# Softmax denominators summed and inverted by row, and a symmetric table half filled by a copy, in a one-core transformer tower

### Which function is being tuned?

```python
# attention
scores = einsum('bqhd,bkhd->bhqk', q, k) / sqrt(d)
probs = softmax(scores, axis=-1)
ctx = einsum('bhqk,bkhd->bqhd', probs, v).reshape(b, s, e)
y = ctx @ Wo.T + bo + emb            # then normalised over the sequence

# recurrence, one 16x16 state for each batch entry and head; k is of unit length
def step(state, inp):
    qt, kt, vt, bt = inp
    kk = kt[..., :, None] * kt[..., None, :]
    bb = bt[..., None, None]
    state = state * (1.0 - bb * kk) + bb * (vt[..., :, None] * kt[..., None, :])
    return state, einsum('bhij,bhj->bhi', state, qt)
```

### What was edited?

In attention, the denominators no longer come from TensorE's product with ones. GpSimd adds the exponentials of each row and head in two steps, 64 to 32 to 16 elements; VectorE sums the 16 that are left and inverts the 16 denominators of a row; ScalarE repeats each inverse 16 times; TensorE transposes the result (two transposes instead of eight products), and ScalarE copies it to SBUF, where VectorE multiplies the context by it. The pipeline becomes four steps of one pair deep instead of three, and each engine has a new order of work.

In the recurrence, beta k k is symmetric in its two indices. VectorE computes the second half of the rows of `xtab` only for the columns 8 to 15; ScalarE fills columns 0 to 7 with a transposed copy from the first half. TensorE expands a unit's factors ahead of its updates, except for the first unit of a pair, where the order stays.

```diff
-            ch.link(nc.vector.tensor_copy(ones_pair[:], row_half[:].unsqueeze(2).broadcast_to([P, 2, D])))
...
-        def turns(eng, work, enter=None):
-
-            for s in range(2):
-                work(0, s, True, s == 1, False)
-            with eng.Fori(1, TURNS) as t:
+        def pairs(t, s, live):
+
+            for back in range(4):
+                yield (t - (back + 1 - s) // 2, (s + back) % 2) if back in live else None
+
+        def turns(work, enter=None):
+
+            for n in range(4):
+                work(*pairs(n // 2, n % 2, range(0, n + 1)))
+            yield
+            for n in range(1, 4):
+                work(*pairs(TURNS + (n - 1) // 2, (n - 1) % 2, range(n, 4)))
+
+        def run(eng, work, enter=None, leave=None):
+
+            prefix = turns(work)
+            next(prefix)
+            with eng.Fori(2, TURNS) as t:
                 if enter:
                     enter(t)
                 for s in range(2):
-                    work(t, s, True, True, True)
-            return [(TURNS, s, False, s == 0, True) for s in range(2)]
+                    work(*pairs(t, s, range(4)))
+            if leave:
+                leave()
+            for _ in prefix:
+                pass
...
+            def logits(i, s):
+                pool.wait_ge(ex_ok[s], START + i)
+                nc.gpsimd.tensor_tensor(logit[s][:], score[:],
+                                        logc[:, bass.ds(2 * i + s, 1)].broadcast_to([P, H, C]), ALU.add)\
+                    .then_inc(sc_ok[s], 1)
+
+            def partial_sums(i, s):
+                p = prob[s][:].rearrange("p (h c) -> p h c", c=C)
+                pool.wait_ge(ex_ok[s], START + i + 1)
+                pool.wait_ge(rd_ok[s], START + i)
+                nc.gpsimd.tensor_tensor(half[s][:], p[:, :, 0:C // 2], p[:, :, C // 2:], ALU.add).then_inc(hf_ok[s], 1)
+                pool.wait_ge(hf_ok[s], START + i + 1)
+                nc.gpsimd.tensor_tensor(quarter[s][:], half[s][:, :, 0:C // 4], half[s][:, :, C // 4:], ALU.add)\
+                    .then_inc(dn_ok[s], 1)
+
+            def work(p0, p1, p2, p3):
+                if p0:
+                    logits(*p0)
+                if p1:
+                    partial_sums(*p1)
+
+            run(nc.gpsimd, work)
...
-            def finish(i, s):
+            def denominators(i, s):
+
+                dve.wait_ge(dn_ok[s], START + i + 1)
+                dve.wait_ge(rr_ok[s], START + i)
+                ch.link(nc.vector.reduce_sum(den[s][:], quarter[s][:], AX.X))
+                nc.vector.reciprocal(rden[s][:], den[s][:]).then_inc(rd_ok[s], 1)
+
+            def normalise(i, s):
 
                 dve.wait_ge(cx_mm[s], START + i + 1)
-                ch.link(nc.vector.reciprocal(rden[s][:], ps_c[s][:, 1].rearrange("p k c -> p (k c)")))
-                nc.vector.tensor_tensor(cx_t[s][:].rearrange("p k c -> p (k c)"),
-                                        ps_c[s][:, 0].rearrange("p k c -> p (k c)"), rden[s][:], ALU.mult)\
-                    .then_inc(cx_ok[s], 1)
+                dve.wait_ge(rs_ok[s], START + i + 1)
+                dve.wait_ge(y_mm[s], START + i)
+                nc.vector.tensor_tensor(cx_t[s][:].rearrange("p k c -> p (k c)"), ps_c[s][:, 0:E],
+                                        r_sp[s][:].rearrange("p k c -> p (k c)"), ALU.mult).then_inc(cx_ok[s], 1)
...
-            def work(t, s, new, old, older):
-                if new:
-                    softmax_input(t, s)
-                if older:
-                    output(t - 1, s)
-                if old:
-                    finish(t - 1 + s, 1 - s)
-
-            rest = turns(nc.vector, work, lambda t: ch.enter(t, 6, 1))
-            ch.leave(TURNS)
-            for w in rest:
-                work(*w)
+            def work(p0, p1, p2, p3):
+                if p0:
+                    softmax_input(*p0)
+                if p2:
+                    normalise(*p2)
+                if p1:
+                    denominators(*p1)
+                if p3:
+                    output(*p3)
+
+            run(nc.vector, work, lambda t: ch.enter(t, 6, 2), lambda: ch.leave(TURNS))
...
+            def repeat_inverse(i, s):
+
+                act.wait_ge(rd_ok[s], START + i + 1)
+                act.wait_ge(rs_mm[s], START + i)
+                nc.scalar.copy(r_rep[s][:], rden[s][:].unsqueeze(2).broadcast_to([P, H, D])).then_inc(rr_ok[s], 1)
+
+            def copy_spread(i, s):
+                act.wait_ge(rs_mm[s], START + i + 1)
+                act.wait_ge(cx_ok[s], START + i)
+                nc.scalar.copy(r_sp[s][:].rearrange("p k c -> p (k c)"), ps_c[s][:, E:2 * E]).then_inc(rs_ok[s], 1)
...
-                for n in range(2):
-                    for g in range(HP):
-                        k, q = divmod(g, HP // KT)
-                        stationary = (ones_pair[:] if n else v_pair[:, g]).rearrange("p s d -> p (s d)")
-                        last = nc.tensor.matmul(ps_c[s][32 * q:32 * q + 32, n, k], stationary, prob_t[s][:, g],
-                                                start=True, stop=True)
+                for g in range(HP):
+                    k, q = divmod(g, HP // KT)
+                    last = nc.tensor.matmul(ps_c[s][32 * q:32 * q + 32, k * P:(k + 1) * P],
+                                            v_pair[:, g].rearrange("p s d -> p (s d)"), prob_t[s][:, g],
+                                            start=True, stop=True)
                 last.then_inc(cx_mm[s], 1)
+
+            def spread(i, s):
+
+                pe.wait_ge(rr_ok[s], START + i + 1)
+                pe.wait_ge(rs_ok[s], START + i)
+                for k in range(KT):
+                    last = nc.tensor.transpose(ps_c[s][:, E + k * P:E + (k + 1) * P],
+                                               r_rep[s][:, k * GB:(k + 1) * GB].rearrange("p h d -> p (h d)"), ident[:])
+                last.then_inc(rs_mm[s], 1)
...
+            def mirror(i, n):
+
+                x = Unit(i, n)
+                act.wait_ge(t_dve, START + 3 * x.v + 1)
+                rows = xtab[x.k][:].rearrange("p i (h j) -> p i h j", j=D)
+                nc.scalar.copy(rows[:, D // 2:, :, 0:D // 2],
+                               rows[:, 0:D // 2, :, D // 2:].rearrange("p j h i -> p i h j")).then_inc(t_act, 1)
...
+                    if n % 4 == 2 and not (last and n > 2 * UN - 4):
+                        mirror(i, n + 2)
...
-                nc.vector.tensor_tensor(out, feat, ps_k[:, x.k * P:(x.k + 1) * P]
-                                        .rearrange("p (h j) -> p h j", j=D).unsqueeze(1)
-                                        .broadcast_to([P, D // 2, HB, D]), ALU.mult).then_inc(t_dve, 1)
+
+                cols = slice(half * D // 2, D)
+                nc.vector.tensor_tensor(out[:, :, :, cols], feat[:, :, :, cols],
+                                        ps_k[:, x.k * P:(x.k + 1) * P].rearrange("p (h j) -> p h j", j=D)[:, :, cols]
+                                        .unsqueeze(1).broadcast_to([P, D // 2, HB, D - cols.start]), ALU.mult)\
+                    .then_inc(t_dve, 1)
...
+                if x.block == 2:
+                    pe.wait_ge(t_act, START + x.v + 1)
...
-                        updates(i, n + 1)
-                        factors(i, n + 1)
+                            updates(i, n + 1)
+                            factors(i, n + 1)
+                        else:
+                            factors(i, n + 1)
+                            updates(i, n + 1)
                     if n % UN == 3 and not (last and n > UN):
```

More of the change, by code:

```diff
@@ L181, in token_attention @@
     v_pair = sb("v_pair", [P, HP, 2, D])
-    ones_pair = sb("ones_pair", [P, 2, D])
     base = sb("base", [P, E])
@@ L344, in token_attention @@
         prob_t = [sbx(f"prob_t{i}", [P, HP, P]) for i in range(2)]
-        rden = [sbx(f"rden{i}", [P, E]) for i in range(2)]
+        half = [sbx(f"half{i}", [P, H, C // 2]) for i in range(2)]
+        quarter = [sbx(f"quarter{i}", [P, H, C // 4]) for i in range(2)]
+        den = [sbx(f"den_h{i}", [P, H]) for i in range(2)]
+        rden = [sbx(f"rden_h{i}", [P, H]) for i in range(2)]
+        r_rep = [sbx(f"r_rep{i}", [P, H, D]) for i in range(2)]
+        r_sp = [sbx(f"r_sp{i}", [P, KT, P]) for i in range(2)]
         cx_t = [sbx(f"cx_t{i}", [P, KT, P]) for i in range(2)]
@@ L349, in token_attention @@
         ps_t = ctx.enter_context(nc.psum_tensor("ps_t", [P, HP * P], F32))
-        ps_c = [ctx.enter_context(nc.psum_tensor(f"ps_c{i}", [P, 2, KT, P], F32)) for i in range(2)]
+        ps_c = [ctx.enter_context(nc.psum_tensor(f"ps_c{i}", [P, 512], F32)) for i in range(2)]
         ps_y = [ctx.enter_context(nc.psum_tensor(f"ps_y{i}", [P, 512], F32)) for i in range(2)]
@@ L356, in par @@
             return [sem(f"{name}{i}") for i in range(2)]
-        sc_ok, lg_ok, ex_ok, pt_mm, pt_ok, cx_mm, cx_ok, y_mm, y_ok, h_ok = (
```

(39 more changed lines are left out.)

### Where does the old version spend its time?

The page is one execution under the profiler, slowest core; times in us unless marked ns, Lnnn a source line. Parts: engine busy times, 40 slices in busy tenths (PEclk is TensorE's granted clock), DMA queues, the critical chain, the costliest instruction groups (busy, mean ns, idle before and its releaser), DMA issues. The chain is left out here.

```text
span 930.6 us, 20714 instructions
## 1 busy us (share of the span) xinstructions
PE 716.4 (77%) x7932; PEld 480.4 (52%) x7932; DVE 648.7 (70%) x898; ACT 309.8 (33%) x498; POOL 422.3 (45%) x225
## 2 busy tenths in 40 slices
PE   2566649984888888989888889885899769867644
PEld 2344434432666666767666767663677524322221
DVE  2599965777899999999999999993477511110004
ACT  2334424333333434343434333433465311110100
POOL 1434300000599999999999999993111000000000
PEclk9799969998899999999999999997999959888775
DMA  4000010000001000000000000001930279999946
GB/s 104 1 0 0 0 46 1 0 0 12 3 13 35 14 19 27 8 8 11 11 11 11 11 11 9 10 14 35 363 119 1 75 287 399 415 414 419 416 164 212
DMA packets 48890, 86.33 MB, mean 93 GB/s; under 512 B 5232, under 2 KB 32432, under 8 KB 48848
## 3 DMA queue, kind: packets, MB, share of 16 engines
q1 hardware_dynamic: 43248, 81.23, 23.6%
q10 hardware_dynamic: 5600, 4.53, 1.5%
HBM read 76.31 MB, written 9.44 MB: 92 GB/s over the span
## 5 line engine op out<-in xcount | busy, mean ns | idle before, releaser
L793 POOL TENSOR_TENSOR read<-state,q_pos 128x1024 f32<-128x1024 f32 x128 | 301.3, 2358 | 43.8 <-DVE state L888 34.6
L888 DVE TENSOR_TENSOR_SCAN state<-fac,ps_up 128x1024 f32<-128x1024 f32 x128 | 291.6, 2281 | 12.3 <-ACT fac L837 8.4
L837 ACT ACTIVATE fac<-ps_xf 128x1016 f32<-128x1016 f32 x128 | 130.2, 1017 | 232.1 <-PE ps_xf L918 232.1
L918 PE MATMUL ps_up<-hot,utab 64*128 64x128 f32 x2048 | 148.3, 284 | 37.9 <-DVE state L888 35.5
L918 PEld LDWEIGHTS ps_up<-hot,utab 64*128 64x128 f32 x2048 | 126.5, 189 | 88.5 <-DVE state L888 49.5
L918 PE MATMUL ps_xf<-hot,xtab 64*128 64x128 f32 x2048 | 139.1, 274 | 0.0
L918 PEld LDWEIGHTS ps_xf<-hot,xtab 64*128 64x128 f32 x2048 | 127.1, 189 | 0.9 <-ACT fac L837 0.2
L802 POOL TENSOR_TENSOR utab<-tab 128x1024 f32 (+1 forms) x32 | 64.6, 2020 | 117.4 <-SPq L85 117.4
L959 PE MATMUL ps_o<-read,sel 128*32 128x256 f32 x1024 | 81.9, 392 | 4.2 <-POOL read L793 4.2
L879 DVE TENSOR_TENSOR xtab<-tab,ps_k 128x1024 f32<-128x1024 f32 x64 | 76.5, 1196 | 1.5 <-PE ps_k L910 1.5
L382 POOL TENSOR_TENSOR logit<-score,logc 128x1024 f32<-128x1024 f32 x16 | 37.6, 2354 | 68.9 <-ACT prob L433 45.4
(11 more groups left out here) (198 smaller groups left out, 905.5 us busy)
## 6 DMA issues: line engine op xcount, KB each, us to landing
w_sb<-in_L_ffn_w SPq DMA_DIRECT2D x32, 2048.0 KB, 19.5
rec_out<-osb SPq DMA_DIRECT2D x128, 32.0 KB, 1.5
ao<-rec_out SPq DMA_DIRECT2D x8, 512.0 KB, 4.5
out_dram<-res ACTq DMA_DIRECT2D x8, 512.0 KB, 2.8
tok<-in_x SPq DMA_DIRECT2D x2, 512.0 KB, 8.0
exp_out<-eo SPq DMA_DIRECT2D x8, 128.0 KB
oq<-exp_out SPq DMA_DIRECT2D x2, 512.0 KB, 4.1
w_nat<-in_L_tok_Wq SPq DMA_DIRECT2D x1, 256.0 KB, 9.5
```

The source lines that it names most:

```text
L793: nc.gpsimd.tensor_tensor(read[n % 2][:], state[n % 4][:].rearrange("p (b i t) -> p b i t", b=2, i=IB), q_pos[x.s][:, :, x.k].unsqueeze(2) ...
L837: nc.scalar.activation(fac[n % 2][:].rearrange("p (n t) -> p n t", t=T)[:, :, 1:], ps_x[:].rearrange("p (n t) -> p n t", t=T)[:, :, 1:], A ...
L888: nc.vector.tensor_tensor_scan(state[n % 4][:], fac[n % 2][:], ps_u[n % 2][:], 0.0, ALU.mult, ALU.add)\
L918: last = nc.tensor.matmul(dst[:, b * 512 + col * T:b * 512 + (col + 1) * T], stationary[rows], pos[rows], start=True, stop=True)
```

### How long did it take before?

| what | value |
|---|---|
| median of 3 runs | 935.26 us |
| the profiled execution's own time | 932.7 us |
| span of the profiled execution | 930.6 us |
| busy over the span: TensorE, VectorE, ScalarE, GpSimd | 77%, 70%, 33%, 45% |
| attention loop: first and last addition of logits start | 29.3 and 109.9 us |
| attention loop: reductions of successive pairs start | 66.19, 71.85 and 77.50 us |
| recurrence, 240 to 650 us: granted TensorE clock | 0.98 |

### Faster or slower?

New time over old: 0.967, so faster.

With the whole change the kernel takes 902.47 us (median of 4 runs, 901.27 to 905.70) against 933.89 us for the kernel before (4 runs, 932.22 to 935.46). The ratio is 0.967, 95% interval 0.9642 to 0.9698: 31 us faster, and inside the predicted range of 893 to 918 us. The profiled execution of the kernel after took 905.70 us, the longest of its four, and its span is 904.0 us; that of before took 932.7 us with a span of 930.6 us. So the two traces differ by 26.6 us, somewhat less than the medians.

The account below looks back on a forecast made before the run. The prediction took VectorE to bound both attention and the recurrence. Savings of 15 us in attention and 17 us in the recurrence sum to 32 us, 935 to about 903 us; it predicted 904 us, between 893 and 918.

Parts of the forecast that it names:

- Attention is bound by VectorE: Attention loop, kernel before: VectorE is the limit, busy 21.80 of 23 us.
- Attention saves 1.0 us a pair: Attention loop: a pair's 5.66 us becomes about 4.6 to 4.7, 15 us over 15 pairs.
- ScalarE and TensorE have room: Attention loop: ScalarE and TensorE have room under the change; no size given.
- The longer drain costs about what the dropped reciprocal gives back: End of attention: the longer drain and the dropped reciprocal about cancel; no size given.
- GpSimd just stays under VectorE in attention: Attention loop: GpSimd's additions of 1.2 and 0.6 us make 4.2 us a pair with the logits, just under VectorE.
- The half-size products save 16 us of VectorE in the recurrence: Recurrence: 32 of 96 table products shrink from 1024 to 512 elements, 1.20 to about 0.69 us, 16 us of VectorE.
- The transposed copy that fills half of the table falls into ScalarE's idle time: Recurrence: the added copy on ScalarE falls into idle time; no size given.
- TensorE's expanding the factors ahead of the updates removes most of the 8.4 us of waits: Recurrence: expanding factors first removes most of the 8.4 us that the scans waited for factors.
- GpSimd and TensorE hold the recurrence to 17 of 21 to 24 us: Recurrence: up to 21 to 24 us, counted as 17, with GpSimd busy 362.44 and TensorE 354.67 of 410 us.
- The strongest way to slower: Attention: GpSimd's sums stay behind the exponential, 7.5 us a pair; recurrence saves only 10 us; about 955 us; slower: 0.05.

### Why was the prediction right, and where its steps missed?

Main cause of the outcome: VectorE set both stages, and the change took work from it in each, while in the recurrence TensorE's order had to change so that this work counted. The attention part alone made the kernel 15.0 us faster (933.9 to 918.9 us), the recurrence part alone 17.3 us (to 916.6), both together 31.4 us (to 902.5). Within the recurrence part the smaller table products with TensorE's old order gave nothing (933.4 us), the new order alone 7.5 us (926.4), and both 17.3 us. The forecast was 904 us.

- Attention is bound by VectorE: held. With the kernel before and nothing changed but a reciprocal of 16 instead of 256 elements, 0.25 us instead of 1.75, successive pairs came 4.24 us apart instead of 5.72.
- Attention saves 1.0 us a pair, a pair taking 4.6 to 4.7 us: mis-sized. It takes 4.94 us, so it saves 0.78 us, 11.7 us over 15 pairs in the trace. The prices of the new instructions were about right (the sum 0.41 us against 0.42, the short reciprocal 0.25 against 0.17, an estimate for which no row was given). What was missing is that VectorE's copy of six statistics, 0.17 us before, takes 0.56 us in the median, since GpSimd now works at that moment; with that copy's source moved to PSUM it took 0.17 us again and a pair 4.73 us, 0.99 us less than before.
- ScalarE and TensorE have room: missed in a detail. The inverted denominators, repeated 16 times and transposed, go through both, and 8 of the 16 normalisations waited for them, 6.4 us in all: two while the loop fills, two while it drains, four between. Each of those four stands behind eight transposes that took 1.77 to 1.91 us, and none of the eight steady normalisations behind transposes of 1.04 us waited. Ahead of the wait at 69.38 us of the trace with the whole change the transposes had a granted clock of 0.55, almost wholly the lower level of 1.2 GHz; in the next pair it was 1.00 (2.4 GHz). TensorE had stood idle 1.04 and 1.03 us in the pair before the slow ones, but 1.04 and 0.91 us also before fast ones, so what lowered the clock stays open. That the lower clock causes these waits is read from the trace and was not tested.
- The longer drain costs about what the dropped reciprocal gives back: held, 121.0 us before and 121.3 us after from the last row reduction of attention to the first scan.
- GpSimd just stays under VectorE in attention: held. It was busy 19.94 of 23 us and VectorE 20.92. GpSimd's additions took 1.28 and 0.74 us against estimates of 1.2 and 0.6.
- The half-size products save 16 us of VectorE in the recurrence: right in the work, 17.0 us less on the page, but not by themselves in the time. With the half-size product and the mirrored copy, and TensorE's order as before, the kernel took 933.4 us, as before: VectorE's 17.1 us less work became 17.2 us more waiting. The prediction took the new order for an extra; it is what makes the smaller product count, and then only by half: 8.6 us from first to last scan on top of the order's own 9.2.
- The transposed copy that fills half of the table falls into ScalarE's idle time: held. The 32 copies took 34.8 us, and ScalarE was busy 175 of 350 us in the recurrence.
- TensorE's expanding the factors ahead of the updates removes most of the 8.4 us of waits: right for the order alone, which took the kernel to 926.4 us with those waits gone. In the kernel with both they are back at 8.2 us, one at the first unit of each pair, because VectorE arrives there sooner. There the updates, the factors and the activation still follow the end of a scan one behind the other, 3.3 us, while VectorE has only 2.9 us of work; the queries are done by then.
- GpSimd and TensorE hold the recurrence to 17 of 21 to 24 us: the amount was right (17.9 us from first to last scan), the reason not. The shares it reasoned from were taken over 410 us, of which some 16 lie behind the last scan; within the stage GpSimd was busy 91%, TensorE 89% and VectorE 98% before the change. Every wait of a scan after the first, but for 0.4 us, is for factors at a pair's start, so by the trace it is the order of TensorE's and ScalarE's steps that holds there, and not how full an engine is; a kernel with factors first there too was not tried. GpSimd still waited 21.7 us for scans, so it was not what stopped them.

That the final number came so near is in part luck, as it was closer than its parts: the attention loop in the trace gave 3 us less than its term and the recurrence 1 us more, and the medians moved by 5 us more than the two traces did, since the profiled execution was the longest of the four of the new kernel. The strongest way to slower, GpSimd's sums waiting behind the exponential at 7.5 us a pair, didn't come about: the sums take the exponential of the step before, and GpSimd waited only 12.0 us for exponentials in the whole loop, against 45.4 before.

### What carries over to other kernels?

Before counting work taken from the busiest engine as time, add up the chain that runs through the other engines between two of its instructions. Here a chain of 3.3 us, from the end of a scan to the next scan but one, just fitted under the product and the scan that VectorE does meanwhile, also 3.3 us, so 0.5 us less work gave nothing until steps of that chain were overlapped, and still gives nothing where they aren't. And when an order of work is changed, look for the place that still has the old one (here the first unit of each pair): the next wait is there, 8.2 us in this kernel.

### What did the runs show of the hardware?

A small SBUF-to-SBUF copy on VectorE (128 x 6) took 0.17 us while GpSimd was idle. While GpSimd added two SBUF operands it took 0.29 to 0.70 us in 13 executions and ended within 0.03 us of GpSimd's instruction; the same copy from PSUM took 0.165 us beside the same addition. The Trainium skill, "SBUF — State Buffer", section "Who interferes with whom", says that a VectorE copy in a two-port mode and a GpSimd instruction exclude each other for a whole instruction. The traces agree in that the copy ended with GpSimd's instruction each time; that this copy runs in such a mode no trace shows. The Trainium skill says in the same section that a VectorE instruction with at most one SBUF input, outside those modes, does not contend with GpSimd. The traces agree: the scans, which read one input from SBUF and one from PSUM, took 2281 ns on average before and 2277 after, and never more than 2289, beside a GpSimd that was busy 91% and 95% of the time.

VectorE's reciprocal took 1754 ns for 256 elements a row and 252 ns for 16, where a multiplication of 256 elements took 424 ns. ScalarE's transposed copy of 512 elements took 1.09 us in 32 executions, while its copy of 512 elements for the queries, out of PSUM and without the transposition, took 0.59 us.
